# Depthwise layers as 64x64 quarter products on two 8x8 patches, and a dense layer that contracts four pixel rows

## The chip, the cores and the metric

The program runs on the 8 cores of one Trainium2 chip; each core computes one image of the batch. The metric is device time in microseconds (us) of the slowest core. Engines of a core: PE (TensorE, matrix products), DVE (VectorE), ACT (ScalarE), POOL (GpSimd) and SP (SyncE, which here only issues transfers), besides 16 DMA engines.

## What is computed

Four residual layers on an image of 32 channels and 384x384 pixels. `gn` normalizes over groups of two channels and all pixels.

```
x = x + dw(gn(x), w1_0, b1_0, w2_0, b2_0)     # depthwise 3x3, kernels made from the pooled input
x = x + conv(sign(gn(x)), sign(W))            # dense 3x3, 32 -> 32 channels
x = x + dw(gn(x), ...)                        # layer 2 of the reference
x = x + dw(gn(x), ...)                        # layer 3 of the reference

def dw(v, w1, b1, w2, b2):
    kernels = (relu(v.mean((2, 3)) @ w1 + b1) @ w2 + b2).reshape(b, 32, 3, 3)
    return depthwise 3x3 convolution of v with kernels, zero padding
```

Below, the three depthwise layers are called the first, the second and the third (`d` = 0, 1, 2 in the code); the dense layer lies between the first and the second.

## The kernel before

**Layout.** An image is cut by residues: partition q of 128 holds the pixels whose row is one of 8 residues modulo 8 and whose column is one of 16 modulo 16. `y[128, 32, 1152]` holds, per partition and channel, 48 x 24 = 1152 pixels in fp32 and stays in SBUF through all layers. A 3x3 depthwise convolution of a channel is then a 128x128 matrix over the partitions, plus the neighbours outside of the 8x16 patch, which lie in `halo`: 52 copied rows a channel, shifted by one place, and a row of ones.

**A depthwise layer** (`depthwise` on PE, DVE and the others). It begins with the statistics: `layer_taps` on PE, `deviations`, `variances`, `hidden_layer` and `first_weights` on DVE. Then 16 pairs of channels follow. For a pair PE runs `centers` (L1015): 2 channels x 3 banks (`THIRDS`, 384 columns each), each a 128x128 fp32 product, which stands in the trace as two instructions; then `edges` (L1026): the same six banks with 64 halo rows of one channel in the lower and of the other in the upper half of the partitions. ACT or DVE evict a bank pair to `y` (L578, L841, L844), which frees it for the next pair (`acc_free`). DVE builds the weights of the next chunk of two pairs meanwhile (L712, L723).

**The first layer** also prepares the signs: after its centres PE sums the pair before (`sign_sums`, L1006), ACT makes the mean (L585) and the two sign planes (L600) and only then evicts its bank pair of the next pair (L578, `evict` after `pair_signs`). POOL writes the signs to DRAM (`write_signs`, L401).

**Halo copies** go by batches of two pairs. SP issues 12 DMAs of 8 partitions for a batch (`copy_halo`, L360), POOL 8 of one partition. In the first layer they read `x` in DRAM, later `y` in SBUF. `HALO_SLOTS` = 3 batches fit. `border` on POOL (L501) waits for both kinds and then mends four strips a pair, 8 instructions a batch; PE's `edges` wait for it. POOL issues the corners of batch b+3 before it mends batch b+2, and SP runs ahead on its own.

**The dense layer.** Signs are fp8, 32 channels of one pixel residue on 32 partitions, 4 pixels deep (128 contracted rows). There are 6 windows of 8 grid rows. SP loads a window's signs from DRAM (L415), double-buffered. PE computes one block of 4 banks after the other: side products on column tiles of 32 and 64 (L1099), then the 128x128 centre (L1103). ACT evicts to fp16 (L638), DVE turns 32x32 blocks (L919, two of 48x32 elements a window), POOL adds three quarters of the result to `y` (L524), DVE one quarter (L924). DVE takes the statistics of the sum (L894) of 26 channels, ACT of 6.

## Time and profile before

| | us |
|---|---|
| median of 2 runs (578.37 to 579.87) | 579.12 |
| span of the profiled execution, core 4 (slowest) | 577.1 |
| spans of the 8 cores | 572.8 to 577.1 |
| PE busy | 452.3 (78%) |
| DVE busy | 338.0 (59%) |
| POOL busy | 253.7 (44%) |
| ACT busy | 231.4 (40%) |
| DMA, mean of the span | 127 GB/s, 73.34 MB |

Busy is the time in which an engine has work; "idle before, releaser" is the time it waited just before such instructions and what ended the wait. In the chain that ended last, "issue" is time for which the profile shows no releaser.

### The profile page before, as it was taken

To read this page: it belongs to the slowest core of one execution; us is meant where nothing else is said; L and a number is where in the kernel's file an instruction comes from. 1 tells how busy PE (TensorE), PEld (TensorE's weight loads), DVE (VectorE), ACT (ScalarE), POOL (GpSimd) and SP (SyncE) were. 2 spreads that over 40 slices of the span, in tenths; PEclk is the share of its full clock that TensorE was granted. 3 is DMA by queue.
4 is the path that set the end of the run, shared out by engine and by line. 5 is a ranking of instruction groups with operands and counts; after the bars stand their busy time and mean duration, and the time that the engine had idled before them with its cause. 6 is when DMAs were issued, how large, how long until landed. Compare 5 with 4: busy or idle time off the path is not lost.

```text
span 577.1 us, 7500 instructions; the slowest of 8 cores (572.8 to 577.1 us)
## 1 busy us (share of the span) xinstructions
PE 452.3 (78%) x2522; PEld 227.7 (39%) x2522; DVE 338.0 (59%) x898; ACT 231.4 (40%) x443; POOL 253.7 (44%) x417
## 2 busy tenths in 40 slices
PE   0000469999999749999994889999998999939866
PEld 0000245555555413333331445555554555425433
DVE  0535469776675201698889979867766844313301
ACT  0658714445554403457558603334332132212212
POOL 9400051666630000776665836757664253345220
PEclk9999989999999869999998899999999999969998
DMA  8999730444427365688800144444444567747644
GB/s 232 314 329 331 253 125 9 118 118 119 120 73 115 57 76 53 53 69 73 72 2 1 22 82 78 81 81 78 85 77 74 143 207 232 240 112 232 207 175 164
DMA packets 47100, 73.34 MB, mean 127 GB/s; under 512 B 34643, under 2 KB 37078, under 8 KB 43222
## 3 DMA queue, kind: packets, MB, share of 16 engines
q1 hardware_dynamic: 37168, 48.64, 42.7%
q10 hardware_dynamic: 2742, 17.99, 8.0%
q0 software_dynamic: 7152, 6.24, 3.6%
q8 instruction: 20, 0.33, 0.3%
q14 instruction: 18, 0.15, 0.1%
HBM read 33.73 MB, written 23.99 MB: 100 GB/s over the span
## 4 chain that ended last, share of the span: by engine, by line
PE 61%; DVE 13%; SPq 8%; DMA 7%; issue 7%; ACT 3%; ACTq 0%; DVEq 0%
PE acc L1015 33%; PE acc L1026 17%; PE acc L1099 7%; SPq L425 6%; DMA y<-x 5%; DVE arena L919 4%; DVE dense_stats L894 3%; ACT arena L638 2%; DMA arena<-signs 2%; SPq L430 1%; PE acc L1103 1%; DVE turned L705 1%; DVE agg L903 1%; DVE acc L712 1%; DVE arena L723 1%
## 5 line engine op out<-in xcount | busy, mean ns | idle before, releaser
L1015 PE MATMUL acc<-y,arena 128*128 128x384 f32 x576 | 202.7, 499 | 3.0 <-DVE arena L723 2.3
L578 ACT ACTIVATE y<-acc 128x768 f32<-128x768 f32 x99 | 76.2, 807 | 182.5 <-PE acc L1026 182.5
L1015 PEld LDWEIGHTS acc<-y,arena 128*128 128x128 f32 x576 | 105.1, 191 | 98.5 <-issue 27.2
L1026 PE MATMUL acc<-arena 64*128 64x384 f32 x576 | 109.9, 515 | 17.7 <-issue 17.7
L501 POOL TENSOR_SCALAR arena<-arena,cst,fill 128x24 f32<-128x24 f32 (+1 forms) x192 | 77.0, 421 | 102.6 <-issue 75.4
L971 PE MATMUL acc<-cst 128*128 128x384 f32 x96 | 40.8, 574 | 75.1 <-DMA y<-x 66.1
L524 POOL TENSOR_TENSOR y<-arena,y 128x1536 f32<-128x1536 f16 x18 | 64.9, 3632 | 74.2 <-DVE arena L919 74.2
L1099 PE MATMUL acc<-arena,wd_side 128*32 128x384 fp8e4 (+3 forms) x1104 | 77.9, 326 | 14.0 <-DMA arena<-signs 9.0
L1026 PEld LDWEIGHTS acc<-arena 64*128 64x128 f32 x576 | 53.9, 192 | 61.7 <-issue 37.0
L360 POOL DMA_DIRECT2D arena<-y x128 | 65.9, 522 | 25.7 <-PE acc L1026 24.8
L919 DVE STREAM_TRANSPOSE arena<-arena 128x1536 f32<-128x1536 f32 x12 | 34.8, 2954 | 44.7 <-ACT arena L638 44.7
L638 ACT ACTIVATE arena<-acc 128x768 f16<-128x768 f32 x48 | 35.7, 811 | 61.0 <-PE acc L1103 43.5
L844 DVE COPY y<-acc 128x768 f32<-128x768 f32 x15 | 14.4, 957 | 76.0 <-PE acc L1026 76.0
L971 PEld LDWEIGHTS acc<-cst 128*128 128x128 f32 x96 | 21.1, 226 | 89.4 <-issue 74.3
L1099 PEld LDWEIGHTS acc<-arena,wd_side 128*32 128x32 fp8e4 (+1 forms) x1104 | 28.3, 97 | 66.5 <-issue 49.9
L851 DVE BATCH_NORM_STATS2 arena<-y 128x6 f32<-128x384 f32 x102 | 48.3, 541 | 9.9 <-ACT y L578 8.2
L712 DVE COPY_PREDICATED acc<-masks,turned 128x64 f32<-128x64 uint8 (+1 forms) x153 | 41.1, 268 | 16.5 <-PE acc L1026 12.7
L360 POOL DMA_DIRECT2D arena<-x x64 | 33.0, 524 | 33.3 <-PE acc L1026 33.0
L841 DVE TENSOR_SCALAR_CACHE_REDUCE y<-acc 128x768 f32<-128x768 f32 x30 | 28.6, 957 | 29.3 <-PE acc L1026 29.3
L723 DVE TENSOR_TENSOR arena<-acc,near 128x128 f32<-128x128 f32 (+1 forms) x102 | 41.4, 485 | 1.8
L894 DVE BATCH_NORM_STATS2 dense_stats<-y 128x6 f32<-128x192 f32 x156 | 41.1, 340 | 0.6 <-DVE y L924 0.5
L600 ACT ACTIVATE arena<-y,neg_mean 128x1152 fp8e4<-128x1152 f32 (+2 forms) x34 | 38.8, 1192 | 0.5
(81 smaller groups left out, 273.3 us busy)
## 6 DMA issues: line engine op xcount, KB each, us to landing
y<-x SPq DMA_DIRECT2D x15, 1152.0 KB, 37.8
out<-y ACTq DMA_DIRECT2D x15, 1152.0 KB, 7.4
arena<-y SPq DMA_DIRECT2D x128, 70.5 KB
arena<-signs SPq DMA_DIRECT2D x20, 250.0 KB, 7.6
arena<-y SPq DMA_DIRECT2D x64, 71.9 KB
arena<-x SPq DMA_DIRECT2D x64, 70.5 KB
signs<-arena POOLq DMA_DIRECT2D x7, 625.0 KB, 4.5
arena<-x SPq DMA_DIRECT2D x32, 71.9 KB
```

Of the source, the lines that this page charges most:

```text
L360: eng.dma_start(halo[at:at + n, slot, :, d0:d0 + size], of[source:source + (n - 1) * step + 1:step, first + odd:first + odd + 3:2, s0:s0 + ...
L501: fix = nc.gpsimd.tensor_scalar(strips[kind], strips[kind], cst[:, C_INSIDE + kind:C_INSIDE + kind + 1], fill[:, d % 2, kind, pair:pair + ...
L524: nc.gpsimd.tensor_tensor(to, add, to, ALU.add).then_inc(pool_added, 1)
L578: nc.scalar.activation(y[:, 2 * g:2 * g + 2, k * KN:(k + 1) * KN], acc[:, 2 * k:2 * k + 2, 0:KN], ACT.Identity, accum_out=sums[:, g, k:k + ...
L638: nc.scalar.activation(to.rearrange("p u n -> p (u n)"), acc[:, bank:bank + 2, 0:KN], ACT.Copy).then_inc(dense_seen, 1)
L851: last = nc.vector.bn_stats(pair_stats[:, g % 2, e, k, :], y[:, 2 * g + e, k * KN:(k + 1) * KN])
L894: last = nc.vector.bn_stats(dense_stats[:, c, w, :], y[:, c, w * WN:(w + 1) * WN])
L919: nc.vector.transpose(d_in_pairs[n % D_SLOTS], d_stage_pairs[:, at:at + HN // 2])\
L971: nc.tensor.matmul(acc[:, 0, 0:KN], ones, cst[:, C_SEL:C_SEL + KN], start=True, stop=True)
L1015: nc.tensor.matmul(acc[:, 2 * k + odd, 0:KN], w_center[:, slot, 2 * q + odd, :], y[:, 2 * g + odd, k * KN:(k + 1) * KN], start=True, stop= ...
L1026: nc.tensor.matmul(acc[:, 2 * k + odd, 0:KN], w_halo[at, slot, q, :], halo[at, bt % HALO_SLOTS, q, k * KN:(k + 1) * KN], start=False, stop ...
L1099: nc.tensor.matmul(acc[at, first + t, u * WN:(u + count) * WN], weights, source(w, bi, 2 * t + u, count, di, dj), start=kind == 0, stop=False)
```

## The change

The kernel is laid out anew around 64-row halves; the arithmetic is the same.

- **Patches of 8x8.** A partition half holds one 8x8 patch, two patches side by side make the former 8x16. A patch has its own halo of 36 rows, in the half that the other patch's pixels take, so a channel needs 72 halo rows in place of 52. `halo` now holds 4 pairs in the first layer and 5 later (`EARLY_SLOTS`, `LATE_SLOTS`), before 6.
- **Quarter products.** `centers` and `edges` become `quarters` (L1002): a bank is four 64x64 fp32 products (two row halves x two column halves). PE runs the lower two of bank n and then the upper two of bank n-2 (`BEHIND`), which wait for `first_half`. A product needs its border from the start, not only after the centres. `sign_sums` lies in two halves after the 4th and the 6th bank of a pair.
- **Halo copies.** SP issues 10 DMAs a pair in the first layer and 8 a batch later, POOL 4 and 6 a batch, now of 8 partitions x 4 channels (141 KB) for the most part; POOL issues a batch's rows and mends the same batch right behind them. The first copied batches of the first layer are issued by POOL at the program's start.
- **Loads and stores** of `x` and `out` go in halves of 64 partitions, two DMAs a pair. The last pair's store is no longer cut in thirds.
- **Dense layer.** Four pixel rows x 32 channels are contracted in 3 steps of dx, all in 64-column tiles (768 products in place of 1200). Each window's signs are copied a second time within SBUF (`double_signs`), 4 DMAs of 1.0 MB in all, before PE may start on it. The unit is half a window with all 8 banks; ACT evicts 4 bank pairs, DVE turns the unit in one instruction, POOL makes both additions of it, 24 in place of 18; DVE makes none.
- **DVE** builds the dense weights during the load (6 in place of 16 steps), and the depthwise weights as two tables of equal size (`build`), of which the first pair needs both.

```diff
-            def centers(d, g, k):
...
-                for odd in range(2):
-                    nc.tensor.matmul(acc[:, 2 * k + odd, 0:KN], w_center[:, slot, 2 * q + odd, :],
-                                     y[:, 2 * g + odd, k * KN:(k + 1) * KN],
-                                     start=True, stop=False).then_inc(center_added[k], 1)
...
+                for patch in range(2):
+                    is_halo = (upper != patch) == (d > 0)
+                    moving = halo[rows, 2 * slot_of(d, g) + odd, cols] if is_halo else y[rows, c, cols]
+                    nc.tensor.matmul(acc[patch * HALF:(patch + 1) * HALF, 2 * k + odd, 0:KN], own[:, int(is_halo)],
+                                     moving, start=not upper, stop=bool(upper))\
+                        .then_inc(acc_full[k] if upper else first_half, 1)
...
-                    if b + HALO_SLOTS < BATCHES or d == 1:
-                        corners(first + b + HALO_SLOTS)
-                    if b + 2 < BATCHES:
-                        border(first + b + 2)
+                    if b + 2 < BATCHES or d == 1:
+                        rows(first + b + 2)
+                    if b + 2 < BATCHES:
+                        border(first + b + 2)
...
+            def turn_unit(n):
+                dve.wait_ge(dense_seen, 4 * (n + 1))
+                if n >= D_SLOTS:
+                    for half in range(2):
+                        wait_added(dve, n - D_SLOTS, half)
+                nc.vector.transpose(d_in_pairs[n % D_SLOTS], d_stage_pairs).then_inc(d_turned, 1)
```

**POOL, in the second layer.** Before, in the middle of the layer: the mending of one batch stands behind the corner DMAs of the batch after it.

```order
L501 TENSOR_SCALAR arena<-arena,cst,fill 128x24 [waits halo_corners2,halo_sides2,fill_ready]
L501 TENSOR_SCALAR arena<-arena,cst,fill 128x24 x3
L501 TENSOR_SCALAR arena<-arena,cst,fill 128x48 [waits pool_link]
L501 TENSOR_SCALAR arena<-arena,cst,fill 128x48 x3
L360 DMA arena<-y 1x2x1127 [waits pool_added,ring_ready,dve_added,acc_full2]
```

Of the change, the same place (`halo_rows`, `halo_cols` are the copies of POOL and SP):

```order
L380 DMA arena<-y 8x4x1128 [waits pool_added,acc_full2]
L380 DMA arena<-y 8x4x1128 x3
L380 DMA arena<-y 2x4x1128 x2
L550 TENSOR_SCALAR arena<-arena,cst,fill 128x2x24 [waits halo_rows0,halo_cols0,fill_ready]
L550 TENSOR_SCALAR arena<-arena,cst,fill 128x2x24 x3
L550 TENSOR_SCALAR arena<-arena,cst,fill 128x96 [waits pool_link]
L550 TENSOR_SCALAR arena<-arena,cst,fill 128x96 x3
```

The DMAs that a batch's mending waits for now stand right ahead of it, and each mending instruction covers two channels.

**PE, in the first layer.** Before, one pair from its second bank pair on: the sum L1006 stands behind all six centres and ahead of the edges.

```order
L1015 MATMUL acc<-y,arena 128x384 [waits acc_free1]
L1015 MATMUL acc<-y,arena 128x384
L1015 MATMUL acc<-y,arena 128x384 [waits acc_free2]
L1015 MATMUL acc<-y,arena 128x384
L1006 MATMUL acc<-sums,cst 128x3 [waits acc_free2,neg_seen,acc_free1,acc_free0]
```

Of the change, the same stretch, from the second bank pair to the second half of the sum:

```order
L1002 MATMUL acc<-arena 64x384 [waits acc_free1]
L1002 MATMUL acc<-y,arena 64x384
...
L1019 MATMUL acc<-sums,cst 64x3 [waits acc_free2,neg_seen,acc_free1,acc_free0]
L1019 MATMUL acc<-sums,cst 64x3
L1002 MATMUL acc<-arena 64x384 [waits acc_free2]
L1002 MATMUL acc<-y,arena 64x384
...
L1019 MATMUL acc<-sums,cst 64x3 [waits neg_half]
L1019 MATMUL acc<-sums,cst 64x3
```

The sum that ACT waits for is complete only behind the sixth bank, four banks after the wait on `acc_free1`.

**DVE, in the dense layer.** Before, one window:

```order
L919 STREAM_TRANSPOSE arena<-arena 128x48x32 [waits pool_added,dense_seen]
L919 STREAM_TRANSPOSE arena<-arena 128x48x32 [waits pool_added,dve_added]
L924 TENSOR_TENSOR y<-arena,y 128x16x96 [waits d_turned]
L894 BN_STATS dense_stats<-y 128x6 [waits pool_added]
L894 BN_STATS dense_stats<-y 128x6 x9
```

Of the change:

```order
L908 STREAM_TRANSPOSE arena<-arena 128x48x32 [waits pool_added,dense_seen]
L892 BN_STATS shared<-y 128x6 [waits pool_added]
L892 BN_STATS shared<-y 128x6 x9
L908 STREAM_TRANSPOSE arena<-arena 128x48x32 [waits pool_added,dense_seen]
L892 BN_STATS shared<-y 128x6 [waits pool_added]
L892 BN_STATS shared<-y 128x6 x15
```

The addition L924 is gone, the two turns of a window stand apart, and the 16 statistics behind the second turn wait for an addition of POOL.

## Rows read from the trace of the kernel before

**Rows 1.** Stages: us, busy time of each engine, granted PE clock, DMA share, GB/s.

```profile
core 4: us, PE busy (x) PEld busy (x) DVE busy (x) ACT busy (x) POOL busy (x), PEclk, DMA share, GB/s
0.00:76.00 76.00, 8.22 (x16) 4.34 (x16) 30.01 (x72) 41.62 (x62) 22.36 (x32) 1.00 0.90 286
100.00:191.00 91.00, 90.84 (x362) 50.06 (x364) 59.80 (x158) 47.34 (x85) 43.01 (x95) 1.00 0.47 111
191.00:209.00 18.00, 7.32 (x20) 3.67 (x16) 2.23 (x7) 4.93 (x9) 0.00 (x0) 0.79 0.40 47
340.00:438.00 98.00, 97.34 (x376) 51.54 (x376) 75.76 (x215) 33.22 (x45) 62.84 (x136) 1.00 0.44 80
450.00:572.00 122.00, 104.58 (x384) 55.23 (x384) 43.81 (x113) 25.71 (x32) 42.53 (x96) 0.93 0.61 191
```

**Rows 2.** The chain that ended last: start us, us, what.

```profile
46.99 29.10 DMA y<-x
117.46 2.13 PE acc L1026 x12
359.04 4.07 PE acc L1015 x12
504.71 9.02 issue
513.74 4.21 PE acc L1026 x12
```

**Rows 3.** Timeline of the first layer, one pair: start us, us, engine, instruction, wait before.

```profile
127.57 2.23 PEld L1015 LDWEIGHTS acc<-y,arena 128*128 128x128 f32 x8 [0.56 <-ACT y L578]
130.25 0.28 PE L1006 MATMUL acc<-sums,cst 128*128 128x3 f32 x2
130.87 2.40 ACT L600 ACTIVATE arena<-y,neg_mean 128x1152 fp8e4<-128x1152 f32 x2
133.17 0.79 ACT L578 ACTIVATE y<-acc 128x768 f32<-128x768 f32 x1
```

**Rows 4.** Groups by form: count, busy us, mean ns of one, idle before and releaser.

```profile
L360 POOL DMA_DIRECT2D arena<-y x128 | 65.9, 522 | 25.7 <-PE acc L1026 24.8 <-POOL y L524 0.7 <-issue 0.3
L501 POOL TENSOR_SCALAR arena<-arena,cst,fill 128x48 f32<-128x48 f32 x96 | 43.4, 480 | 2.4
L501 POOL TENSOR_SCALAR arena<-arena,cst,fill 128x24 f32<-128x24 f32 x96 | 33.6, 361 | 100.2 <-issue 75.4 <-DMA arena<-y 16.1 <-DVE fill L776 5.6
L524 POOL TENSOR_TENSOR y<-arena,y 128x1536 f32<-128x1536 f16 x18 | 64.9, 3632 | 74.2 <-DVE arena L919 74.2
L919 DVE STREAM_TRANSPOSE arena<-arena 128x1536 f32<-128x1536 f32 x12 | 34.8, 2954 | 44.7 <-ACT arena L638 44.7
L712 DVE COPY_PREDICATED acc<-masks,turned 128x128 f32<-128x128 uint8 x63 | 19.5, 310 | 14.2 <-PE acc L1026 12.7
```

**Rows 5.** DMA issues over the span: KB each, median us from issue to landing.

```profile
out<-y ACTq DMA_DIRECT2D x15, 1152.0 KB, 7.4
arena<-signs SPq DMA_DIRECT2D x20, 250.0 KB, 7.6
arena<-y POOLq DMA_DIRECT2D x64, 8.8 KB, 2.9
```

**Rows 6.** Timeline of SP (second layer, then third) and of POOL at the second layer's start.

```profile
354.30 18.25 SPq L360 DMA_DIRECT2D arena<-y  x17
492.95 37.53 SPq L360 DMA_DIRECT2D arena<-y  x26
...
340.94 3.39 POOL L501 TENSOR_SCALAR arena<-arena,cst,fill 128x24 f32<-128x24 f32 x8 [10.66 <-DMA arena<-y]
```

**Rows 7.** Timeline of DVE and ACT in the dense layer, and at its end.

```profile
250.87 2.92 ACT L638 ACTIVATE arena<-acc 128x768 f16<-128x768 f32 x4 [3.90 <-DVE arena L919]
252.67 6.84 DVE L894 BATCH_NORM_STATS2 dense_stats<-y 128x6 f32<-128x192 f32 x26
267.41 2.92 ACT L638 ACTIVATE arena<-acc 128x768 f16<-128x768 f32 x4 [3.88 <-DVE arena L919]
360.79 2.83 DVE L851 BATCH_NORM_STATS2 arena<-y 128x6 f32<-128x384 f32 x6
```

More of the change, by code:

```diff
@@ L145, in taps_masks, with masks_of @@
-    def taps_masks(at, place, second):
-        first = C_MASKS + second * (M_TY + M_TX)
+    cst[:, C_UNIT:] = 1.0
+    def masks_of(at, y, x, which):
         ty = np.zeros((3, R), np.float32)
         tx = np.zeros((3, 4), np.float32)
-        near = np.zeros((S, R), np.float32)
-        y, x = place
+        near = np.zeros((R, 8), np.float32)
         for t in range(3):
-            for i in range(R):
-                ty[t, i] = y - pixel(i * (S // 2))[0] == t - 1
+            for m in range(R):
+                ty[t, m] = y - row_of(m) == t - 1
@@ L155, in taps_masks @@
             tx[t, (x - t + 1) % 4] = 1.0
-        for j in range(S):
-            near[j] = abs(x - j) <= 1
+        for m in range(R):
+            for j in range(8):
+                near[m, j] = abs(y - row_of(m)) <= 1 and abs(x - j) <= 1
+        first = C_MASKS + which * M_SET
         cst[at, first:first + M_TY] = ty.reshape(-1)
-        cst[at, first + M_TY:first + M_TY + M_TX] = tx.reshape(-1)
-        cst[at, C_MASKS + M_BAND + second * P:C_MASKS + M_BAND + (second + 1) * P] = near.reshape(-1)
@@ L190, in shape_constants @@
+    dense = np.zeros((P, DX, 2, 3, 3), np.float32)
+    for q in range(P):
+        for dx in range(DX):
+            for a in range(2):
+                dy = q // SUBS - 1 - a
+                if abs(dy) <= 1:
+                    dense[q, dx, a, dy + 1, dx] = 1.0
     cst[:, C_DENSE:C_MASKS] = dense.reshape(P, -1)
@@ L517, in _ @@
                 if d == 1:
-                    for w in range(WINDOWS):
-                        for second, half in ((0, 0), (0, 1), (1, 1)):
-                            n = w * D_HALVES + second
+                    for n in range(UNITS):
+                        for half in range(2):
                             pool.wait_ge(d_turned, n + 1)
@@ L1019, in edges @@
[L1019 to L1028 removed]
+                if d > 0:
+                    pe.wait_ge(w2_in, 16 * d)
@@ new lines, in layer_taps, with quarters @@
+                nc.tensor.matmul(ps_taps, hidden[:], w2_sb[:], start=False, stop=True).then_inc(taps_ready, 1)
+                turn_over(4)
+            def quarters(d, n, upper):
+                g, k, odd = n // BANKS, n % BANKS // 2, n % 2
+                c = 2 * g + odd
+                rows = slice(upper * HALF, (upper + 1) * HALF)
+                own = weights[min(d, 1)][rows, g // BATCH_PAIRS % W_CHUNKS, :, c % BATCH_CH]
+                cols = slice(k * KN, (k + 1) * KN)
+                for patch in range(2):
+                    is_halo = (upper != patch) == (d > 0)
[3 more added lines that the diff above has]
+                        .then_inc(acc_full[k] if upper else first_half, 1)
@@ new lines, in sign_sums @@
+            def sign_sums(g, upper):
+                if not upper:
+                    wait_evicted(pe, g + 1)
+                    if g > 0:
+                        pe.wait_ge(neg_seen, g)
+                    else:
+                        pe.wait_ge(weights_ready, 2 * BATCH_PAIRS + 1)
+                else:
+                    pe.wait_ge(neg_half, 2 * (g + 1))
+                rows = slice(upper * HALF, (upper + 1) * HALF)
+                for half in range(2):
+                    nc.tensor.matmul(ps_sign[half * HALF:(half + 1) * HALF, g, upper], ones[rows, 0:HALF],
+                                     sums[rows, g, :], start=True, stop=True)\
+                        .then_inc(neg_sum_ready if upper else neg_half, 1)
```

842 lines of the change are left out of this document (428 added, 414 removed).

## Prediction

> **What bounds the kernel now.** I read the stages first [rows 1]. The load (0 to 76 us) is DMA at 286 GB/s and a share of 0.90. In the first and second depthwise layers PE is busy 90.84 of 91 and 97.34 of 98 us; the dense layer lies between 209 and 332 us; in the third PE is busy 104.58 of 122 us. The chain says the same: a pair costs 4.07 us of centres and 2.13 of edges [rows 2], 6.2 together, in the first layer 6.54 (a period that repeats from 100 us on). In the third layer "issue" stands in the chain for 9.02 us, behind it PE runs its 12 edges in 4.21 instead of 2.13 us [rows 2]: PE waited for a border, and had lost half of its clock. What was late there is the halo: SP needs 37.53 us for 26 copies, against 18.25 us for 17 in the second layer [rows 6].
>
> So PE bounds two layers, and the reader should ask at once what stands next to it there. There are three such things.
>
> First, in the first layer there is a loop. PE takes up the second bank pair at 127.57, sums the pair before at 130.25, ACT makes the signs (130.87, 2.40 us) and only then evicts (133.17, 0.79 us) [rows 3]; with the accumulator's read, PE takes the bank pair again at 134.1. That is 2.7 us on PE plus 3.8 us through ACT, 6.5 us: the period is this loop as much as PE's work.
>
> Second, POOL in the later layers: for a batch of two pairs 8 DMA issues at 522 ns and 8 mending instructions, four at 361 and four at 480 ns [rows 4], 7.5 us of a batch's 12.4. It hides the landing of the copies by issuing a batch ahead.
>
> Third, SP: 1.07 us for each copy of 70.5 KB [rows 6], 12 a batch make 12.9 us. It is barely fast enough, too.
>
> **The change, part by part.**
>
> *PE.* A bank was one 128x128 and half a pair of 64-row products. Now it is four 64x64 products, each two instructions. Two halo products on different row halves already run side by side: 12 instructions in 2.13 us, 0.355 a pair of them [rows 2]. If four quarters also run side by side, a bank costs 2 x 0.34 = 0.68 us at most (0.65 without the 0.1 us at each change of tile shape), a pair 3.9 to 4.1 in place of 6.2 us. No row has fp32 on column tiles; the bounds are 0.65 us a bank and 1.3 (only two side by side). I take 0.65, as the rows have row tiles of fp32, and column tiles of fp8, side by side. This alone would take 2.3 x 16 = 37 us from each layer. It is hidden unless what stands behind PE is faster as well.
>
> *First layer.* The loop stays: from the wait for the second bank pair to the end of the sum PE now has four banks, 4 x 0.65 = 2.6 us, and 0.15 for the small products, then the same 3.8 us. That is 6.55 us. In 4 of 16 pairs ACT also evicts the first bank pair ahead, 0.9 us, 0.25 on average: 6.8 us a pair, +4 us. `first_weights` has 21 chained DVE steps ahead of the first product, before 10, at about 0.25 us (the copies of 128x128 take 310 ns [rows 4]): +2.7 us. Together **+7**. POOL's own cycle here (4 issues 2.1, landing 4, mending 4.8, signs 0.6: 11.5 us a batch) lies beneath 13.6.
>
> *Mending.* An instruction covers 48 and 96 elements instead of 24 and 48. From 361 and 480 ns [rows 4] I extrapolate 480 and 720: 4.8 us a batch. The low bound is the same price a piece, 3.4 us; I take 4.8, as the trend of the two rows gives it.
>
> *Second layer.* POOL now issues 6 DMAs (3.1 us), waits for exactly these to land, then mends. Landing: at least the 2.9 us of an 8.8 KB copy [rows 5]; at most, at SP's 1.07 us for 70.5 KB, the four of 141 KB need 8.6 us from the first issue plus 2.9, which is 8.4 us behind the last issue. I take 5, nearer to the low end because POOL's copies come from four different places and SP's often from the same. A cycle is 3.1 + 5 + 4.8 = 12.9 us a batch (9.4 to 16.3), 6.45 a pair, and 3.1 us more for each batch that the ring cuts in two. DVE has 3 copies and 2 products a pair (1.6 us), six statistics (2.83 us [rows 7]) and 0.5: 5.0 us, hidden. From the last addition of the dense layer: POOL's first mending waited 10.66 us for copies [rows 6], now twice the bytes on POOL's side come on top, PE starts some 3 us later, batches 2 to 7 are done by POOL at +40 and then at 13 each (16 for the last), the layer ends at +117 in place of +113: **+4**. PE's gain is gone here: POOL's cycle takes its place.
>
> *Third layer.* Before, 127 us from the third layer's fill to its end. After, the same cycle with stores beside it: landing 7, 14.5 to 16 us a batch. The first two batches are copied already, batch 2 is ready at +23, batch 7 at +102, the last two pairs need 8.8: 111. **-17** (-28 with a cycle of 12.9, 0 with 18). PE will stand 5 us and more in each batch and come back at half clock as at 513.74 [rows 2]; this is hidden under POOL's cycle except in the last batch.
>
> *Signs and dense layer.* The 18 us from the first layer's end to the dense start [rows 1] get the doubling on top: 4 DMAs, 1.0 MB. Such a load of four takes 7.6 us a DMA [rows 5], in pieces of 250 bytes; doubling moves pieces of 2 to 6 KB, like a store (1152 KB in 7.4 us [rows 5]). I take +6 (3 to 8). The second window's load waits in SP's queue behind the doubling of the first: +2. A window's loop was 16.54 us (250.87 to 267.41 [rows 7]), PE work and ACT's waiting. Now PE needs about 9 us, and the loop is: turn, four additions of 3.63 us on POOL [rows 4], of which DVE waits for the third (10.9 us), 16 statistics at 0.263 us (4.2, from 6.84 for 26 [rows 7]), the next turn 2.95 us [rows 4]: 18.1 us. Over five windows that is +8, given back since the first turn comes after half a window's work instead of a whole one, and the two turns are no longer in one chain. The dense layer is 0; with the doubling **+8**.
>
> *Load and stores.* POOL fetches 1.2 MB of halo at the start, before 0.2, and w2 brings 0.3 MB less: +2 at 286 GB/s. The halves of 64 partitions are not in the trace: at best they cost nothing, at worst they go like the copies of few partitions (70.5 KB in 1.07 us). They are far nearer to the whole ones; I take +4 more, **+6**. The page "SBUF — State Buffer" of the Trainium skill (The DMA port swizzle) says that 64 partitions reach only 8 of the 16 ports, about 218 GB/s; no row here shows it. By it the load of 18.9 MB would take 87 us, not about 66, unless the two halves overlap. The last store is whole instead of in thirds: 7.4 us to land [rows 5] against about 4: **+3**.
>
> **Sum**, on the profiled 577.1: +6 +7 +8 +4 -17 +3 = +11, so 588. The median lies 2 us above the profiled span; with a little of the doubt in POOL's favour I write 589.
>
> **The rivals.**
>
> *POOL is quick (faster).* If mending costs 3.4 us and the copies land in 3, a cycle is 9.5 us, below DVE's 10 a batch. The second layer is then 17 + 80 = 97 instead of 117 (-20), the third about -12 more. This gives 557. It decides where a cycle falls beneath 11 us. For it: most of a short POOL instruction may be fixed. Against it: 24 to 48 elements cost 119 ns, and 10.66 us of waiting for copies at 340.94 [rows 6].
>
> *Column tiles of fp32 don't run side by side (slower).* 1.3 us a bank gives 7.7 us a pair and a loop of 9.2 in the first layer: +38, +25, +20: 672. Partly (0.9 a bank): 605. For it: no such row. Against it: two row tiles are clean.
>
> *A half reaches only part of the DMA engines (slower).* 18.9 MB at 286 GB/s are 66 us [rows 1]; if one half alone gets half of that rate and a third of the load is such time, +22 more in the load, and +5 in the last stores (a third of two 7.4 us): 616. For it: the load is DMA-bound at 0.90 [rows 1], so each loss shows. Against it: two halves are queued at once and may mix.
>
> *The doubling shows in each window (slower).* A window's signs need 12 + 6 us after the window two before; against 18.1 us that is just hidden. 3 us more would give +12: 601.
>
> **How the numbers follow.** Forecast as summed (575 to 603) 0.45; POOL quick 0.22; halves 0.13; column tiles wholly or partly 0.12; doubling 0.08. The range 560 to 622 leaves out about 0.2: the lower part of the second case and the upper part of the column tiles. Faster means below 567.5, slower above 590.7 (2%, about what a measurement of this kernel can tell): of the forecast's own 0.45 a little over half lies within; faster 0.24, same 0.34, slower 0.42.
>
> **What would show it.** A pair's period in the first layer near 6.8 us with PE waiting for ACT's eviction; POOL's mending waiting for DMA about 5 us in each batch of the second and third layers, with a batch period of 13 to 16 us, and PE waiting for the border; windows of 18 us with DVE's statistics behind POOL's addition; the last of y landing at 82 us. Wrong would be: eight 64x64 instructions that need more than 0.7 us, mending at 420 ns a piece, landing within 3 us, or a load beyond 90 us.

## The result, and the profile of the changed kernel

The changed kernel takes **655.1 us** (652.8 to 657.4) against 579.1: a ratio of 1.130 (95% interval 1.125 to 1.135), slower by 76 us. I had predicted 589 with a range of 560 to 622.

Since the trace has all 8 cores, the stages can be told as medians over them (us). A stage ends with PE's last product of it; "load" is the time up to PE's first sum of statistics, "signs" the time from the first layer's last product to the first dense one, "stats" from the last dense product to the second layer's first sum.

| | load | first | signs | dense | stats | second | third | tail | span |
|---|---|---|---|---|---|---|---|---|---|
| before | 75.7 | 114.8 | 19.2 | 100.8 | 21.9 | 107.5 | 130.9 | 4.8 | 574.5 |
| changed | 97.3 | 136.7 | 26.0 | 93.7 | 24.2 | 107.2 | 152.6 | 8.0 | 647.2 |
| difference | +21.6 | +21.9 | +6.8 | -7.1 | +2.3 | -0.3 | +21.7 | +3.2 | +72.7 |
| predicted | +6 | +7 | +8 in all three | | | +4 | -17 | +3 | +11 |

Three stages carry the loss, and I had one of them as a gain. The load's end differs by core, 85.8 to 103.2 us (before 73.0 to 77.8). The profiled core 0 is an early one. Three of its stages, to be read beside [rows 1] (same columns; core 0, not 4):

```profile
10.00:70.00 60.00, 0.00 (x0) 0.00 (x0) 27.69 (x69) 29.80 (x45) 3.56 (x7) 1.00 1.02 244
110.00:210.00 100.00, 62.94 (x668) 31.20 (x672) 37.19 (x106) 43.83 (x78) 34.61 (x70) 0.85 0.48 109
490.00:640.00 150.00, 85.73 (x751) 40.10 (x753) 46.53 (x159) 24.34 (x30) 47.55 (x95) 0.80 0.66 162
```

PE is busy 63 of 100 us in the first layer and 86 of 150 in the third, where it was the bound before; its granted clock in these two is 0.85 and 0.80, before 1.00 and 0.93. The load has every DMA engine busy (1.02) and still moves only 244 GB/s in the stretch from 10 to 70 us (209 to 258 over the cores), where the kernel before has 313 GB/s (311 to 314).

**PE did what the change says.** Rows of one and the same kind from PE's timeline in the third layer (start, duration), two at half and two at full clock:

```profile
580.16 0.86 PE L1002 MATMUL acc<-arena 64*64 64x384 f32 x2
580.80 0.85 PE L1002 MATMUL acc<-arena 64*64 64x384 f32 x2
...
584.16 0.49 PE L1002 MATMUL acc<-arena 64*64 64x384 f32 x2
584.48 0.49 PE L1002 MATMUL acc<-arena 64*64 64x384 f32 x2
```

From one to the next are four instructions, one for each quarter, and 0.32 us (0.64 at half clock). A bank is eight instructions, twice that step, so it takes about 0.65 us: four fp32 quarters run side by side.

**The first layer's chain of waits:**

```profile
137.16 0.79 ACT y L619 x2
138.09 5.35 PE acc L1002 x30
143.53 1.26 PE acc L1002 x13
145.40 2.40 ACT arena L643 x2
147.81 0.79 ACT y L619 x2
148.65 1.51 PE acc L1002 x14
150.22 1.29 PE acc L1002 x12
```

From 148.65 on this is the loop that I had summed: 1.51 + 1.29 on PE, then sum, signs, eviction, 6.69 us a pair. But at 138.09 the piece for the same four banks takes 5.35 us, where the two pieces at 148.65 take 2.80 (the chain counts only part of the instructions in each). PE had waited longer, 3.86 us, since ACT evicted two bank pairs there, and came back at half clock (granted clock 0.50 over the next 3 us). Most waits of the regular loop are 2.4 us long, like the one at 155.34, behind which the clock stays at 1.00:

```profile
138.09 0.87 PE L1002 MATMUL acc<-arena 64*64 64x384 f32 x1 [3.86 <-ACT y L619]
...
155.34 0.53 PE L1002 MATMUL acc<-arena 64*64 64x384 f32 x1 [2.39 <-ACT y L619]
```

POOL in the same layer, with the wait before in brackets, and the last of SP's ten copies for the batch's second pair:

```profile
130.87 2.13 POOL L380 DMA_DIRECT2D arena<-x  x4 [0.34 <-PE acc L1002]
...
136.74 0.56 SPq L380 DMA_DIRECT2D arena<-x  x1
142.76 3.97 POOL L550 TENSOR_SCALAR arena<-arena,cst,fill 128x48 f32<-128x48 f32 x8 [9.76 <-DMA arena<-x]
```

A batch takes POOL 16.75 us (from 130.87 to the next batch's first issue at 147.62), not 11.5: POOL waits 9.8 us behind its last issue, not 4. The trace's semaphore counts show for what: POOL's own four copies of this batch have landed at 141.2 us, 8.2 us behind their last issue, and SP's last copy, which POOL waits for as well, at 142.6. SP's copies are the last to land in all six such cycles on all 8 cores, 0.4 to 2.8 us behind POOL's.

**POOL in the second layer (first two rows) and in the third:**

```profile
426.79 3.81 POOL L550 TENSOR_SCALAR arena<-arena,cst,fill 128x48 f32<-128x48 f32 x8 [5.22 <-DMA arena<-y]
440.73 3.81 POOL L550 TENSOR_SCALAR arena<-arena,cst,fill 128x48 f32<-128x48 f32 x8 [6.93 <-DMA arena<-y]
...
485.08 7.63 POOL L550 TENSOR_SCALAR arena<-arena,cst,fill 128x48 f32<-128x48 f32 x16 [4.80 <-DVE fill L800]
504.11 3.28 POOL L380 DMA_DIRECT2D arena<-y  x6 [11.41 <-PE acc L1002]
525.40 3.81 POOL L550 TENSOR_SCALAR arena<-arena,cst,fill 128x48 f32<-128x48 f32 x8 [18.01 <-DMA arena<-y]
...
581.10 3.81 POOL L550 TENSOR_SCALAR arena<-arena,cst,fill 128x48 f32<-128x48 f32 x8 [7.42 <-DMA arena<-y]
611.23 3.81 POOL L550 TENSOR_SCALAR arena<-arena,cst,fill 128x48 f32<-128x48 f32 x8 [23.12 <-DMA arena<-y]
```

In the second layer the cycle lies around the forecast one (6 issues 3.3, landing 5.2 to 8.2, mending 3.8: 12.2 to 15.3 us, forecast 12.9). In the third the six waits are 82.7 us in sum, 13.8 on average, where I had put 7; on the other cores they are 71.5 to 75.7 us in sum, 12 to 12.6 on average. And batch 2, the first that has to be copied in this layer, comes late from the start: POOL can issue its copies only at 504.11, 19 us behind the layer's fill at 485.08 (17 to 19 on all cores), and has mended it 44 us behind the fill (41 to 47), where the prediction has +23. The totals of waits in the third layer have a row that I hadn't thought of, ACT waiting for "issue":

```profile
POOL arena L550 <- DMA arena<-y: 82.7, 6, 23.1
PE acc L1002 <- POOL arena L550: 35.6, 5, 11.5
ACT y L619 <- issue: 35.3, 8, 6.6
```

What ACT does in that time, from its timeline:

```profile
531.26 6.43 ACTq L707 DMA_DIRECT2D out<-y  x2
537.75 0.81 ACT L619 ACTIVATE y<-acc 128x768 f32<-128x768 f32 x1 [6.59 <-issue]
```

Issuing the two halves of a store holds ACT for up to 6.4 us, and an eviction for which PE waits stands behind it. The first half's issue takes 0.55 to 0.8 us, the second's 0.6 to 5.9.

**The dense layer** runs at 16.45 us a window (turns at 298.86 and 315.31): an addition takes 3.12 us instead of 3.63, three 9.28, then 16 statistics 4.2 and the turn 2.84.

```profile
298.86 2.84 DVE arena L908
301.77 9.28 POOL y L572 x3
311.14 1.22 DVE shared L892 x5
...
315.31 2.83 DVE arena L908
```

### The profile page after: what moved, and what is told of

The parts are those of the page before. It is cut to its first block, busy times and chain, and to the rows that moved or that the text cites. A ratio compares the mean times of both kernels' runs of the same rounds, so it can differ in the third digit from the quotient of the medians.

```text
span 650.6 us, 9220 instructions; the slowest of 8 cores (634.7 to 650.6 us)
## 1 busy us (share of the span) xinstructions
PE 362.9 (56%) x3368; PEld 196.6 (30%) x3368; DVE 313.8 (48%) x913; ACT 231.6 (36%) x443; POOL 257.7 (40%) x376
## 4 chain that ended last, share of the span: by engine, by line
DMA 24%; PE 19%; POOL 16%; SPq 15%; DVE 13%; ACT 7%; issue 4%; ACTq 1%; POOLq 0%; DVEq 0%
PE acc L1002 15%; DMA arena<-y 15%; POOL y L572 7%; SPq L469 7%; POOL arena L550 5%; ACT arena L643 4%; POOL arena L380 4%; SPq L476 4%; DVE shared L892 3%; DMA signs<-arena 3%; SPq L380 3%; DMA arena<-signs 2%; DMA y<-x 2%; DVE arena L908 2%; ACT y L619 2%
## 5 line engine op out<-in xcount | busy, mean ns | idle before, releaser
L1002 PE MATMUL acc<-y,arena 64*64 64x384 f32 x1152 | 242.7, 566 | 87.7 <-POOL arena L550 54.3
L1002 PE MATMUL acc<-arena 64*64 64x384 f32 x1152 | 242.4, 566 | 42.0 <-ACT y L619 28.7
L550 POOL TENSOR_SCALAR arena<-arena,cst,fill 128x48 f32<-128x48 f32 (+1 forms) x192 | 90.5, 491 | 203.2 <-DMA arena<-y 125.5
L1002 PEld LDWEIGHTS acc<-y,arena 64*64 64x64 f32 x1152 | 103.8, 154 | 176.1 <-issue 136.0
L1002 PEld LDWEIGHTS acc<-arena 64*64 64x64 f32 x1152 | 95.1, 153 | 69.3 <-issue 38.3
L963 PE MATMUL acc<-b_sb,cst 128*128 128x288 f32 x126 | 45.9, 525 | 89.5 <-DMA y<-x 78.9
L1078 PE MATMUL acc<-arena,wd 128*64 128x384 fp8e4 (+2 forms) x768 | 62.6, 334 | 46.3 <-DMA arena<-arena 46.3
L380 POOL DMA_DIRECT2D arena<-y x114 | 62.6, 554 | 13.6 <-PE acc L1002 13.0
L1078 PEld LDWEIGHTS acc<-arena,wd 128*64 128x64 fp8e4 x768 | 42.5, 127 | 66.7 <-DMA arena<-arena 47.9
L892 DVE BATCH_NORM_STATS2 shared<-y 128x6 f32<-128x192 f32 x156 | 41.5, 347 | 21.5 <-POOL y L572 21.5
L859 DVE BATCH_NORM_STATS2 parts<-y 128x6 f32<-128x384 f32 x102 | 49.1, 546 | 2.4 <-ACT y L619 2.1
L853 DVE COPY y<-acc 128x768 f32<-128x768 f32 x16 | 15.3, 957 | 65.1 <-PE acc L1002 65.1
L783 DVE BATCH_NORM_STATS2 parts<-y 128x6 f32<-128x384 f32 x45 | 22.0, 545 | 29.7 <-DMA y<-x 29.7
```

Of the source, the lines that this page charges most:

```text
L380: eng.dma_start(halo[to:to + (n - 1) * to_step + 1:to_step, at:at + 2 * count, d0:d0 + size], of[source:source + (n - 1) * step + 1:step, ...
L550: fix = nc.gpsimd.tensor_scalar(strips[kind], strips[kind], cst[:, inside:inside + 1], fill[:, d % 2, kind, pair:pair + 1], ALU.mult, ALU.add)
L859: last = nc.vector.bn_stats(pair_stats[:, g % 2, e, k, :], y[:, 2 * g + e, k * KN:(k + 1) * KN])
L892: last = nc.vector.bn_stats(dense_stats[:, c, w, :], y[:, c, w * WN:(w + 1) * WN])
L963: nc.tensor.matmul(acc[:, 0, 0:C * TAPS], ones, b2_sb[:], start=True, stop=True)
L1002: nc.tensor.matmul(acc[patch * HALF:(patch + 1) * HALF, 2 * k + odd, 0:KN], own[:, int(is_halo)], moving, start=not upper, stop=bool(upper))\
```

## Experiments

All stage times below are medians over the 8 cores, as in the table.

**1 to 3. The halves of 64 partitions.** First both kernels with the other kind of transfer.

```diff
 # whole_ls, from the changed kernel (stores likewise)
-                for patch in range(2):
-                    at = slice(HALF * (1 - patch), HALF * (2 - patch))
-                    sp.dma_start(y[at, 2 * g:2 * g + 2, :]..., patch_rows(x, patch, ...)...)
+                sp.dma_start(y[:, 2 * g:2 * g + 2, :]..., x[:, 2 * g:2 * g + 2]...)
 # before_halves, from the kernel before (stores likewise)
+                for half in range(2):
+                    rows = slice(64 * half, 64 * half + 64)
+                    sp.dma_start(y[rows, at, :]..., x[rows, at]...)
```

> The changed kernel, with each pair's load and store as one transfer of 128 partitions in the order of x and out again (so the pixels of the two patches stand exchanged and the output is another; times of transfers and engines are not touched by values). Theory A (the halves of 64 partitions are a cost of their own, in the load and again in the third layer, where stores and halo copies share the DMA engines): the load ends at 76 to 79 us instead of 87.1, the wait of POOL's mending for copies in the third layer, 82.6 us in six cycles, falls by some 20 us, the whole is 655 - 10 - 20 = 625. Theory B (the third layer is slow because halo copies are slow by themselves): only the load gains, 645.

625.6 us (ratio 1.076, 1.070 to 1.082), 30 less than the changed kernel: load 78.5 instead of 97.3, third layer 146.2 instead of 152.6, tail 5.7 instead of 8.0. The total is that of theory A by luck: the load gives 19 us, not 10, and the third layer 6, not 20. An ACT row of its third layer shows that the issue is cheap again, in every store from the fourth on:

```profile
570.25 0.34 ACTq L703 DMA_DIRECT2D out<-y  x1
```

> The kernel before, with each pair's load and store in two transfers of 64 partitions and nothing else changed. Theory A: the load ends at 85 to 88 us instead of 76.1 (the same 11 us as in the changed kernel), and the third layer, which already waited 9.02 us once for its borders, loses some 10 us more: 579 + 10 + 10 = 599. Rival (the load of the changed kernel ends late because of POOL's early halo copies and not of the halves): 579 to 582.

621.9 us (ratio 1.071, 1.065 to 1.077): load 103.0 (+27), third layer 143.7 (+13), tail +1.2, nothing else. Twice what I expected. So some 41 of 580 us hang on nothing but the cut of the transfers into a lower and an upper half. Is it their size?

```diff
-                    rows = slice(64 * half, 64 * half + 64)
+                    rows = slice(half, P - 1 + half, 2)
```

> The kernel before, with each pair's load and store in two transfers of 64 partitions again, but of every second partition (even, then odd) instead of the lower and the upper 64. Same number of transfers, bytes and pieces as in the run with lower and upper halves, which took 622 us. Theory A (what costs is that all 64 partitions lie on one side): 579 to 585, first sum of statistics at 75 to 79 us. Rival (what costs is a transfer of only 64 partitions, wherever they lie): 615 to 625, first sum at 100 us or later.

578.6 us, ratio 1.000 (0.997 to 1.003). The stretch from 10 to 70 us of the load, lower and upper halves first, even and odd partitions second:

```profile
10.00:70.00 60.00, 0.00 (x0) 0.00 (x0) 18.86 (x46) 25.98 (x40) 11.04 (x22) 1.00 1.02 223
...
10.00:70.00 60.00, 5.40 (x10) 3.04 (x11) 27.77 (x67) 39.36 (x60) 10.98 (x22) 1.00 0.96 312
```

The same number of transfers, bytes and partitions: 223 GB/s if all lie on one side (221 to 229 over the cores), 312 if they are spread (308 to 314). This settles the cause of these 41 us: it is which partitions a transfer touches, not its size. It is also what the page "SBUF — State Buffer" of the Trainium skill (The DMA port swizzle) states, about 218 GB/s for 0..63, and the trace agrees within 5%. By an estimate from its figure the load would have ended at 87 us, and the changed kernel's first sum stands at 88.8 us on the profiled core, at 97 in the median.

**4. Two queues.** Does it help to have both halves in transfer at once? ACT issues the halves of one patch, SP the others.

```diff
-                for patch in range(2):          # SP: both
+                for patch in range(1):          # SP: patch 0
+            for g in range(PAIRS - 1):          # ACT: patch 1
+                act.dma_start(y[0:HALF, 2 * g:2 * g + 2, :]..., patch_rows(x, 1, ...)...)
```

> The changed kernel, with the halves of one patch of the load issued by ACT and those of the other by SP, so that both 64-partition halves are always in transfer at once; stores as they were. If a single queue's alternating halves cost the load its rate because each half reaches only part of the way into SBUF (theory A), two queues give it back: PE's first sum of statistics stands at 78 to 82 us (before 77, changed kernel 86 to 103 by core), the whole is 655 - 17 = 638. If the cost is that of the shorter transfers as such, the load stays: 652 to 658.

681.3 us (ratio 1.174, 1.166 to 1.181), slower still, which neither side of the expectation has. From 10 to 70 us:

```profile
10.00:70.00 60.00, 0.00 (x0) 0.00 (x0) 0.00 (x0) 0.00 (x0) 3.54 (x7) 1.00 1.02 253
```

The whole is slower for another reason than the rate: a small load of parameters stood behind 15 large ones in ACT's queue and landed at 84.6 us, ACT and DVE did nothing until then, their statistics started at 85 us and PE's first sum came at 124.3. The rate itself rose: 259 GB/s in the median of the cores (253 to 268), where the changed kernel has 226 (209 to 258) and whole transfers 300 (295 to 302), and the last of `y` landed at 85.3 to 88.6 us instead of 83.9 to 101.5. The page "DMA: Bandwidth & Descriptors" of the Trainium skill (Rules for kernel authors) says of two transfers to disjoint partition halves not to bother, as they serialize, and to use one of 128 partitions. The trace agrees that one is better; here two queues gave back part of the loss. So my argument that two halves "are queued at once and may mix" holds only in part, and some 45% of the gap from 226 to 300 GB/s was closed. Why not more is not shown.

**5. No stores.** The stores of 15 pairs are left out.

> The changed kernel without the stores of its first 15 pairs (only the last pair is written out). Theory C (the stores are what POOL's copies and SP's queue behind in the third layer): the landing that POOL waits for falls from 13.8 us a batch on average to the 5 to 8 us of the second layer, the cycle from 20.7 to 13 or 14, the third layer is 40 us shorter: 615. Theory B (copies slow by themselves, or the ring of slots): the third layer stays above 140 us, the whole above 640.

616.5 us, as theory C had it: the third layer takes 114.3 us instead of 152.6. That is also what I had predicted for it with stores (131 - 17), but by two errors that cancel: batch 2 is mended 34 to 35 us behind the fill and not 23, and from there to batch 7 it takes 63 to 67 us and not 79. Its POOL, where the wait is 5.3 to 5.7 us from the second batch on (on the profiled core):

```profile
557.91 3.81 POOL L549 TENSOR_SCALAR arena<-arena,cst,fill 128x48 f32<-128x48 f32 x8 [5.30 <-DMA arena<-y]
```

**6. The source of the row copies.**

```diff
-LATE_ROWS = [(HALF, 8, 8, 56, 1, -WS), (0, 8, 8, HALF + 56, 1, -WS),
-             (HALF + 1, 8, 8, 0, 1, WS), (1, 8, 8, HALF, 1, WS),
+LATE_ROWS = [(HALF, 8, 8, 7, 8, -WS), (0, 8, 8, HALF + 7, 8, -WS),
+             (HALF + 1, 8, 8, 0, 8, WS), (1, 8, 8, HALF, 8, WS),
```

> The changed kernel with other source partitions for POOL's four large row copies in the second and third layers: 8 partitions eight apart instead of 8 side by side, same destinations, same bytes (other pixels are copied, so the output is another). Theory D (a copy is slow because it reads 8 neighbouring partitions): the 5 to 8 us that POOL waits for copies in the second layer fall to 2 to 4, the cycle there from about 14 to 11 us, the second layer is 15 us shorter and the third about as much: 625. Rival (the place of the source does not matter, only the bytes and the queue): within 3 us of 655.

629.5 us (ratio 1.083, 1.077 to 1.089): second layer 101.2 (-6, expected -15), third 136.0 (-17). In three batches in the middle of the second layer POOL waits 2.7, 3.9 and 3.9 us instead of 5.2, 6.9 and 8.2; the batch ahead of them still waits 6.3 (6.4 in the changed kernel); there SP's copies, which this edit leaves alone, land last, by some 0.5 us. One of the three:

```profile
438.13 3.81 POOL L550 TENSOR_SCALAR arena<-arena,cst,fill 128x48 f32<-128x48 f32 x8 [3.86 <-DMA arena<-y]
```

Where the 8 source partitions of POOL's copies lie is worth 26 us here. The layout of 8x8 patches makes a row of pixels 8 neighbouring partitions, and so the change brought this along.

**7. The destination of the row copies in the first layer** (same result, other halo partitions).

```diff
-    above, below = 16 * (x // 2) + x % 2, 16 * (x // 2) + 2 + x % 2
+    above, below = 16 * (x // 2) + x % 2, 16 * (x // 2) + 8 + x % 2
```

> The changed kernel with the halo rows below a patch, in the first layer, at partitions 8 and 9 of each 16 instead of 2 and 3 (constants and sources go along, the result is the same). Rows above lie at 0 and 1 of each 16, so the four large row copies of a batch all write the same few partition groups in the changed kernel, and twice as many here. If the landing of 10 us of the first layer comes from there, it falls by 2 to 3 us in each of six waits and the first layer from 137 to some 122 us: 640. If the source in DRAM or SP's 20 short copies a batch set it: first layer 135 to 139, 653 to 657.

658.4 us; first layer 135.1 instead of 136.7. The theory is refuted for this place: spreading the destination by twice gives 1.6 us at most. POOL's own copies do land somewhat sooner behind their last issue (5.2 to 7.4 us, in the changed kernel 6.4 to 8.2), but SP's are still the last in every cycle.

**8 to 10. What binds the first layer.** `no_copies` leaves out all halo copies but those that first fill the ring; `dve_evict` moves one eviction in four pairs; `dve_evict_nc` does both.

```diff
 # no_copies
+                    if bt not in (0, 1, 8, 9, 10):
+                        continue                # POOL still waits for the free slot
 # dve_evict
-        return "act" if k == 1 or (k == 0 and g % 4 == 0) else "dve"
+        return "act" if k == 1 else "dve"
```

> The changed kernel without halo copies, but for those that fill the ring of slots first (two batches of the first layer, three of the second); mending and all waits for free slots stay, so borders are mended copies of other channels. Theory E (the three layers go at the pace of slot free, copy issued, copy landed, mending): the first layer goes to ACT's loop of 6.8 us a pair, 114 instead of 137 us, the second to some 85 instead of 107, the third to 125 instead of 153, the whole to 655 - 75 = 580. Rival F (PE at half of its clock, DVE's or ACT's own work set the layers): the first layer stays above 130 us and the second above 100; above 630.

> The changed kernel, with DVE evicting the first bank pair in all 16 pairs of the first layer (in every fourth pair ACT did). Theory G (in every fourth pair PE waits 3.9 us for ACT's two evictions instead of 2.4, comes back at half clock and takes 5.06 us for 30 instructions, so that pair costs 4.2 us more): without the halo copies' pace this would give 4 x 4.2 = 17 us; with them, at 16.8 us a batch, the first layer can't go below 8.4 us a pair, so here it falls from 137 only to some 131: 649. Rival (the wait in every fourth pair is hidden altogether behind the copies): 655.

> The kernel without halo copies after the first ones (as in no_copies, 577 us), with DVE evicting the first bank pair in all pairs of the first layer. Theory G: now nothing but ACT's loop of 6.7 us a pair is left, the first layer goes from 131 to 114 us and the granted clock of PE stays at 1.0 from one pair to the next: 560. Rival (PE's lost clock in every fourth pair has another cause): 574 to 580.

| | total | first | second | third |
|---|---|---|---|---|
| changed | 655.1 | 136.7 | 107.2 | 152.6 |
| no_copies | 576.7 | 131.2 | 90.9 | 102.2 |
| dve_evict | 658.6 | 139.8 | 105.5 | 152.9 |
| dve_evict_nc | 571.4 | 125.1 | 90.2 | 97.8 |

The second and third layers do hang on the copies: 16 and 50 us. The first does not hang on them alone: 5.5 us without copies, nothing (3 us longer) with the eviction moved, 11.6 with both. The expectations for the first layer were missed in all three runs (114, 131 and 114 us). Two bounds lie side by side, POOL's 16.75 us a batch and ACT's loop with its disturbed pair. `no_copies` shows the disturbed pair by itself, `dve_evict_nc` the same kind of pair without it (chain, one pair each and what follows):

```profile
150.17 0.79 ACT y L628 x2
...
151.10 5.35 PE acc L1011 x30
156.60 1.48 PE acc L1011 x13
158.67 2.40 ACT arena L652 x2
161.08 0.79 ACT y L628 x2
```

```profile
158.36 1.51 PE acc L1011 x14
159.93 1.29 PE acc L1011 x12
161.81 2.40 ACT arena L652 x2
165.06 1.50 PE acc L1011 x14
```

With copies and double eviction gone, a pair takes 6.7 us (158.36 to 165.06) at a granted clock of 1.00; with the double eviction, PE comes back slowly. This happened behind all 24 waits of 3.9 us that the 8 cores of `no_copies` have. The expected 114 us for the first layer was missed nevertheless: 12 us pass before the first product, 14 pairs at 6.7 make 94, and the other 19 go into the first two pairs, where PE runs partly at half clock. One cause is the edit itself: DVE evicts the first pair's banks only when its weight tables are done, and PE waits for it 4.0 to 5.6 us, once a core:

```profile
124.82 0.87 PE L1011 MATMUL acc<-arena 64*64 64x384 f32 x1 [3.98 <-DVE y L859]
```

In `dve_evict` PE stands 3.9 to 6.3 us at the same place on seven cores, which is enough for the 3 us by which that run's first layer is longer.

**11. The ring in the kernel before.** Its halo copies may run only 4 pairs ahead, and POOL issues a batch's corners right ahead of mending it, as in the changed kernel.

```diff
-            if bt >= HALO_SLOTS:
-                eng.wait_ge(acc_full[THIRDS - 1], 2 * BATCH_PAIRS * (bt - HALO_SLOTS + 1))
+            if bt >= 2:
+                eng.wait_ge(acc_full[THIRDS - 1], 2 * BATCH_PAIRS * (bt - 1))
```

> The kernel before, with halo copies that run at most four pairs ahead of PE instead of six, as in the changed kernel's first layer (POOL issues the corners of a batch right ahead of mending it). Theory E: from a free slot SP issues 12 copies (8 to 13 us), they land 3 us later, mending takes 3.4 us, so a batch takes 15 to 19 us where PE needs 12.4 to 13.1: the first layer goes from 115 to 130 to 150 us, the second from 107 to 120 to 140, the whole to 620 to 660. Rival (the ring's length matters little, it is the bytes and the engines' work): within 8 us of 580.

609.4 us (ratio 1.048, 1.040 to 1.057): first layer +2.7, signs +5.0, second +7.0, third +11.7. The direction is that of theory E, its size less than expected in the first and second layers; the run does not tell the shorter ring from the later corners.

**12. Three edits at once** (whole transfers, spread rows, DVE's eviction).

> The changed kernel with three single edits at once: loads and stores in whole transfers of 128 partitions (alone -30 us), POOL's row copies of the second and third layers from partitions eight apart (alone -26 us), DVE evicting the first bank pair in the first layer. Pixels and halo rows are exchanged by it, so the output is another. If the causes are separate they add, but for what the first two share in the third layer: second layer 100 us, third 125 to 135, load as before: 655 - 30 - 20 - 6 = 599. If both of the first two work on the same wait, it stays at 610 or above. Below the 580 of the kernel before only if the ring of slots was no cost.

606.9 us (ratio 1.048, 1.042 to 1.054), load 78.4, second layer 98.7, third 128.4. The singles are -29.5, -25.6 and +3.5, together -51.6, and the three at once give -48.2: the causes are nearly separate. 599 was expected. The first layer stays at 141.5. This is not faster than before either, and its output is another.

**13 and 14. How stores hold up copies.** Stores cut by channel, pieces of 4608 bytes.

```diff
-                for patch in range(2):
-                    act.dma_start(patch_rows(out, patch, slice(2 * g, 2 * g + 2))..., y[..., 2 * g:2 * g + 2, :]...)
+                for c in range(2 * g, 2 * g + 2):
+                    for patch in range(2):
+                        act.dma_start(patch_rows(out, patch, slice(c, c + 1))..., y[..., c, :])
```

> The changed kernel with each store cut by channel, so its pieces in DRAM and SBUF are 4608 bytes a partition instead of 9216 (as the halo copies' are); four transfers a pair in place of two, same bytes. Theory H (DMA engines take pieces of the queues in turn, so a copy that meets a store gets a share by piece, and a third of it with large store pieces): the landing in the third layer, 13.8 us a batch, falls to some 10, the third layer from 153 to 135: 637. Theory I (it is the bytes that are ahead in the engines, whatever their pieces): third layer 150 to 156, 650 to 660.

669.2 us (ratio 1.162, 1.156 to 1.168): the third layer takes 167.9, 15 us more, which neither theory had. Its ACT, whose engine now issues four halves a pair:

```profile
575.54 10.59 ACTq L708 DMA_DIRECT2D out<-y  x4
```

The durations of all store issues on ACT sum to 47.8 us in the changed kernel (32 of 0.5 to 5.9 us), 86.4 here (64), and 5.8 in `whole_ls` (16). ACT's evictions waited 83.7 us behind "issue" here and 35.3 in the changed kernel, while POOL's six waits for copies did not grow (73.0 us against 82.7, and 71.5 to 75.7 on the other cores of the changed kernel). So the 15 us point to the issues on ACT, not to the copies.

> The kernel before with each pair's store cut by channel (two transfers of 590 KB for one of 1.18 MB). Theory H: SP's 26 copies of the third layer in 37.5 us get faster, the waits of 9.02 and 5.7 us for borders shrink, third layer from 131 to 122: 570. Theory I: 578 to 582.

576.5 us, ratio 0.999 (0.997 to 1.001), third layer 130.8: the size of the pieces does not matter there (theory H falls for the kernel before; in the changed one the cost of the issues may cover what it gives).

## Why the prediction was wrong

**Right.** PE's bank of 0.65 us; PE's gain being hidden everywhere; ACT's loop in the first layer (6.55 forecast, 6.69 found); POOL's cycle as the bound of the second layer (-0.3 us against +4; without copies the layer takes 90.9 us instead of 107.2), where two errors offset each other in part: mending took 3.8 to 3.9 instead of 4.8 us a batch, the landing 5.2 to 8.2 instead of 5; the doubling of the signs (signs stage +6.8 against +6).

**Right by luck: the tail** (+3.2 against +3). I put it down to the last store being whole. In `whole_ls`, where it is whole and not cut into halves, the tail is only 0.9 us longer than before (5.7 against 4.8); the other 2.3 us come from the halves.

**Rivals.** "Column tiles don't run side by side" is refuted, "POOL is quick" too: cycles were 12.2 to 15.3 us in the second layer. So is "the doubling shows in each window": windows take 16.45 us.

**Mis-sized: the load** (the term "+4 for halves" in "Load and stores"). The halves alone measured +19 (97.3 us against 78.5 in `whole_ls`); the whole load is at +22 in the median, where +6 was forecast. I put the halves "far nearer to the whole ones" without any row for it. The rival "a half reaches only part of the DMA engines", at 13 in 100, comes nearest, with +22 for what measured +19 beyond whole transfers, but not by its working: it has a third of the load at half of the rate and part of the DMA engines idle, while all were busy (share 1.02) and the rate was 226 GB/s instead of 313 from 10 to 70 us. Experiments 1 to 3 show that the cause is the place of a transfer's partitions, and 4 that issuing both halves at once cures it in part. Why the load ends at 86 us on one core and 103 on another stays open.

**Mis-sized: the first layer** (+7, measured +22). Two steps failed. "In 4 of 16 pairs ACT also evicts the first bank pair ahead, 0.9 us, 0.25 on average": not an average of 0.25 but 4.2 us in each such pair of `no_copies`, since PE's longer wait cost it its clock (from the chain's 144.31 to 161.91, 17.6 us for two pairs in place of 13.4). In the changed kernel it is less in some: the four banks behind such a wait take 5.35, 4.26 and 4.03 us on the profiled core, and 2.80 at full clock. I had written of half clock in the third layer, from [rows 2], and did not carry it to the first. And "POOL's own cycle here (...) lies beneath 13.6": it was 16.75, as the landing was 9.8 us and not 4. The step counts only POOL's copies and puts SP's at nothing. SP issues ten copies for the second pair only once its slot is free (0.56 to 0.85 us each, 6.7 us in all, to 137.3), and they land last in all 48 cycles of the 8 cores. But POOL's own copies, too, took 6.4 to 8.2 us behind their last issue, so without SP's the wait would be 0.4 to 2.8 us shorter and still far from 4. Why POOL's copies take that long is not settled; in `below8` another destination gave 1.6 us at most. Each of the two hides the other, which is why `dve_evict` alone gained nothing.

**Wrong in sign: the third layer** (-17, measured +22, 39 us of the 66 that are missing in all). Two steps failed. "Landing 7": it was 13.8 on the profiled core and 12 to 12.6 on the others. And "batch 2 is ready at +23", which has no working: it was ready at +44 (41 to 47), 10 us of it because the slot for its copies came free only 17 to 19 us behind the fill, where +23 leaves 8, and 10 to 15 because they took 17.3 to 22.2 us to land. Without stores (`no_store`) the landing is at most 6.2 us from the next batch on, and batch 2 is still not ready before +34, so the 114 us of that run match my forecast by cancellation. All in all the stores cost the layer 38 us (152.6 against 114.3). What overlaps with this share: the halves (6 us, `whole_ls`) and the neighbouring source partitions (17 us, `rows_spread`). The kernel before writes the same bytes; its copies run six pairs ahead, and the layer is 12 us longer once they run four (`ring4_before`). ACT's blocked issue is part of the 6 us; its price by itself was measured only upwards (twice the issues, +15 us). How the bytes of the stores delay the copies, by rate or by order in the DMA engines, is open.

**The dense layer** was forecast 0 and came to -7: POOL's additions take 3.12 us and not 3.63, a window 16.45 and not 18.1. The term was a mean over unlike instructions. In the kernel before (shortest, median and longest in ns):

```profile
L524 POOL TENSOR_TENSOR y<-arena,y x18: 3108/3138/4654, 231.5 to 322.4; 128x1536 f32<-128x1536 f16 x18
```

Twelve of the 18 took 3.11 to 3.14 us, and the six of 4.63 to 4.65 are just those beside which DVE's own addition L924 ran for 1.65 us. The changed kernel has no addition on DVE, and all its 24 take 3.09 to 3.14.

## What to carry to other kernels

Cutting a transfer by partitions can cost its rate: 64 neighbouring partitions moved at 223 GB/s where every second one of the 128 gave 312, so a layout that makes halves or rows of 8 neighbours out of the data must be priced in its transfers first. Where an engine that evicts also issues transfers, look at the time of an issue row, not at its count. The faster engine behind a closed loop (slot free, copy, landing, mending) gave nothing here, and an average over pairs hid the one pair in four in which a wait costs the clock as well, as the mean of a group of rows hid the one addition in three that was slow. Where an engine waits for copies of two issuers, both belong in its cycle.

## What the runs showed of the hardware

- In the load, lower and upper halves of 64 partitions in turn moved 221 to 229 GB/s over the cores, even and odd ones 308 to 314 (kernel before). In the changed kernel halves from one queue moved 209 to 258 GB/s, from two queues at once 253 to 268, whole transfers 295 to 302.
- Four fp32 64x64 products on the four quarters of PE run side by side: the pattern repeats after 0.32 us at full and 0.64 us at half clock.
- The issue of a store of 64 partitions took ACT 0.5 to 5.9 us in the changed kernel: the first half of a pair at most 0.8, the second up to 5.9. That of 128 partitions in one piece took 0.34 (once 0.67), and a half with no other store about took 0.6 to 0.7 (`no_store`).
- An addition of 1536 columns took POOL 3.12 us, and 4.64 where an addition of DVE ran beside it for 1.65 us.
- Eight source partitions that lie eight apart, instead of eight neighbouring ones, cut POOL's wait for copies in three batches of the second layer from 5.2, 6.9 and 8.2 us to 2.7, 3.9 and 3.9.
- In the first layer, over the 8 cores: behind waits of 2.3 to 2.5 us PE's granted clock was above 0.95 in the 1.5 us that followed in 67 of 74 cases in `no_copies` and in 94 of 107 in `dve_evict_nc`; where it did not, 14 instructions of the chain took up to 2.83 us instead of 1.51. Behind waits of 3.9 us it was 0.50 to 0.55 in all 24 cases of `no_copies`. In the changed kernel, which waits for borders in between, the counts are 22 of 37 above 0.95 behind 2.3 to 2.5 us, and 12 of 26 at half behind 3.8 to 4.0 us (one above 0.95, the rest between).
